# Post-norm decoder, two layers on eight cores: units in three segments, maxima on row halves, preparation moved into the second self attention

## The diff under test

- A unit is three equal segments of four chunks. In each, the chunks come first, with maxima of the next unit between them, then in the last segment the row and the query, then both pairs of values. The copy of a unit's context follows in the next unit.
- A matmul of the maxima contracts 64 rows instead of 128: it takes the queries' high part only, for two heads on different row halves of the array (`q_hl` rows 0 to 63, `q_odd` rows 64 to 127).
- The low-part copy of the queries (`q_hm`) is made by a DMA instead of VectorE; the reciprocal of the sums stays in PSUM; the context has two buffers.
- All 16 heads are prepared in the front (before: 14, and two in the opening between the first maxima).
- GpSimd splits the gate and up weights, three operations a piece, in the eight rounds of the second self attention. The late weights come in 8 loads that alternate with loads of heads.

```diff
+        SEGMENTS = PAIRS // 2
+        FIRST, SECOND = {0: (0, 1), 1: (3, 4)}, {0: (1, 3), 1: (4, 6)}
...
+        def unit_items(U):
+            items = []
+            for s in range(SEGMENTS):
+                n, g = U * NCH + 4 * s, U * PAIRS + 2 * s
+                items.append(("chunk", n, 0))
+                if s == 0 and U > 0:
+                    items.append(("context", U - 1, 0))
+                items.append(("chunk", n + 1, 0))
+                items += norms_of(U, s)
+                items += maxima_of(U + 1, *FIRST[s]) if s in FIRST else []
+                items += extras(U, s)
+                items += [("chunk", n + 2, 0), ("chunk", n + 3, 0)]
+                items += maxima_of(U + 1, *SECOND[s]) if s in SECOND else []
+                if s == SEGMENTS - 1:
+                    items += [("row", U + 1, 0)] if U + 1 < NU else []
+                    items += [("query", U + 2, 0)] if U + 2 < NU else []
+                items += [("pair", g, 0), ("pair", g + 1, 0)]
...
-        PREP_EARLY = 3 * (HX - 2)
+        PREP_EARLY = 3 * HX
...
-            prep = [("prep", n, 0) for n in range(PREP_EARLY, 3 * HX)]
-            items = ends[:1] + [("turn", 0, 0)] + late + prep[:1] + [("query", 0, 0)] + ends[1:] + prep[1:2]
-            for k in range(MAXIMA):
-                items += maxima_of(0, k, k + 1) + prep[2 + k:3 + k]
-            return items + [("row", 0, 0), ("query", 1, 0)] + [("chunk", 0, 0), ("chunk", 1, 0)]
+            items = ends[:1] + late[:1] + [("turn", 0, 0)] + late[1:] + [("query", 0, 0)]
+            items += maxima_of(0, 0, 2) + [("query", 1, 0)] + maxima_of(0, 2, MAXIMA)
+            return items + [("row", 0, 0)] + ends[1:]
...
-                "qT1": 1, "kT1": 1, "kT1_pause": 4, ("a1", 0, "scores"): 2, ("a1", 0, "turn"): 2, ("a1", 1, "scores"): 2,
+                "qT1": 1, "kT1": 1, "kT1_pause": 4,
...
-                        for s in range(2):
-                            h = 2 * heads + s
-                            last = mm(out[0:T, s, 0:hi - lo], q_hl[i % 2][:, h * T:(h + 1) * T], keyT_hi[j][:, lo:hi])
+                        for s, q in enumerate((q_hl[i % 2][0:LAT, :], q_odd[i % 2][LAT:P, :])):
+                            last = mm(out[0:T, s, 0:hi - lo], q[:, heads * T:(heads + 1) * T],
+                                      keyT_hi[j][s * LAT:(s + 1) * LAT, lo:hi])
...
-                    run(high, w, scale=WSCALE).then_inc(sem("w_high"), 1)
...
-                        V.scalar_tensor_tensor(out=low, in0=w, scalar=WSCALE, in1=high, op0=ALU.mult, op1=ALU.subtract)\
-                            .then_inc(sem("w_split"), 1)
...
-                        V.tensor_copy(q_hm[i % 2][0:LAT, :], q_hl[i % 2][0:LAT, :]).then_inc(sem("q_again"), 1)
...
+                    sp.dma_start(q_hm[i % 2][0:LAT, :], q_hl[i % 2][0:LAT, :]).then_inc(sem(f"q_again{i % 2}"), 16)
...
+            for n, (dst, src) in enumerate(late_loads):
                 sp.dma_start(dst, src).then_inc(sem("late_weights"), 16)
+                if early + n < HX:
+                    load_head(early + n)
...
+            def split_weights(n):
+                need(pool, "kT1_sb", SLOTS - 1)
+                pool.wait_ge(sem("late_weights"), 16 * len(late_loads))
+                high, low, w = split_piece(n)
+                G.tensor_scalar(w, w, WSCALE, 1.0, ALU.mult, ALU.mult).then_inc(sem("w_scaled"), 1)
+                pool.wait_ge(sem("w_scaled"), n + 1)
+                G.tensor_copy(high, w).then_inc(sem("w_high"), 1)
+                pool.wait_ge(sem("w_high"), n + 1)
+                G.tensor_tensor(low, w, high, ALU.subtract).then_inc(sem("w_split"), 1)
...
+                if (stage, slot) in SPLIT_AT:
+                    split_weights(SPLIT_AT[stage, slot])
```

More of the change, by code:

```diff
@@ L281, in decoder_kernel @@
         prob = [prob_ring[:, i, :, :] for i in range(4)]
-        drec = sb("drec", [P, HU])
         psums_of = [score_room[:, 2 * i:2 * i + 2, :] for i in range(2)]
-        ctxn = [b[0][:].rearrange("p n c t -> p (n c t)") for b in (expq, reluq)]
+        ctxn = [[b[i][:].rearrange("p n c t -> p (n c t)") for b in (expq, reluq)] for i in range(2)]
         xTf = sb("xTf", [P, DC, 2 * T], F16)
@@ L346, in decoder_kernel @@
                         (w_norm, a["L1_attn_w_norm"].to_broadcast([T, D]))]
-        late_loads = [(w_f1g[:], a["L1_ffn_w_gate"].rearrange("(c p) e -> p c e", p=P)),
-                      (w_f1u, a["L1_ffn_w_up"].rearrange("(c p) e -> p c e", p=P)),
-                      (w_f1d[:], a["L1_ffn_w_down"].rearrange("(c p) e -> p c e", p=P))]
+        late_loads = [(dst[:, c, :], a[name][c * P:(c + 1) * P, :]) for dst, name in
+                      ((w_f1g, "L1_ffn_w_gate"), (w_f1u, "L1_ffn_w_up")) for c in range(DC)]
+        late_loads += [(w_f1d[:, c:c + 2, :], a["L1_ffn_w_down"][c * P:(c + 2) * P, :].rearrange("(c p) e -> p c e", p=P))
+                       for c in range(0, FC, 2)]
         ROTATE_AT = [FRONT[FRONT.index(first) + n] for first in (("x0", H0 // HPB - 1, "turn"), ("a1", 0, "turn"))
@@ L431, in decoder_kernel @@
         MAXIMA = UH // 2 * NPIECE
-        MAX_AT = (0, 1, 3, 4, MAXIMA, MAXIMA, MAXIMA)
         def maxima_of(U, lo, hi):
[L435 to L443, removed]
-            j, u = divmod(U, UNITS)
[L445 to L457, removed]
@@ L459, in unit_items @@
-        def unit_items(g):
-            U, p = divmod(g, PAIRS)
-            j, u = divmod(U, UNITS)
[L464 to L487, removed]
@@ new lines, in maxima_of, with extras @@
+            return [("max", U, k) for k in range(lo, hi)] if U < NU else []
+        SEGMENTS = PAIRS // 2
+        FIRST, SECOND = {0: (0, 1), 1: (3, 4)}, {0: (1, 3), 1: (4, 6)}
+        ROTATE_SEGMENTS = range(2, 18, 2)
+        def extras(U, s):
+            j, u = divmod(U, UNITS)
+            extra = []
+            if s == 2 and U >= 1:
+                extra.append(("sums", U - 1, 0))
+            if j > 0:
+                full = j < SLOTS - 1
+                if (u, s) == (1, 0):
+                    extra += [("out", j - 1, 0), ("ln5", j - 1, 0)]
+                if (u, s) == (1, 2):
+                    extra.append(("flip", j - 1, 0))
+                if full and u == 2 and s < 2:
+                    extra += [("gate", j - 1, s), ("up", j - 1, s)]
+                if full and (u, s) == (2, 2):
+                    extra += [("down", j - 1, 0), ("final", j - 1, 0)]
+            if j < SLOTS - 1:
+                if (u, s) in KEYS_AT:
+                    extra.append(("keys", j + 1, KEYS_AT.index((u, s))))
+                if (u, s) == (2, 1):
+                    extra.append(("turn", j + 1, 0))
+            return extra
@@ new lines, in decoder_kernel, with norms_of @@
+        KEYS_AT = ((1, 0), (1, 1), (2, 0))
+        def norms_of(U, s):
+            j, u = divmod(U, UNITS)
+            if (u, s) == (1, 1) and j > 0:
+                return [("ln5_end", j - 1, 0)]
+            if (u, s) == (3, 0) and 0 < j < SLOTS - 1:
+                return [("final_end", j - 1, 0)]
+            return []
+        def unit_items(U):
[15 more added lines that the diff above has]
+                items += [("pair", g, 0), ("pair", g + 1, 0)]
+                if U * SEGMENTS + s in ROTATE_SEGMENTS:
+                    items.append(("rotate", 0, HALF * 4 + ROTATE_SEGMENTS.index(U * SEGMENTS + s)))
@@ L488, in unit_items @@
             return items
         SPLITS = 2 * DC * 2
-        SPLIT_AT = [u * PAIRS + p for u in range(UNITS) for p in (PAIRS - 2, PAIRS - 1)]
+        SPLIT_AT = {(("a1", n, "turn"), SLOTS - 1): n for n in range(SPLITS)}
         def split_piece(n):
@@ L498, in split_piece @@
             return [w_f1s[which][low][:, c, lo:hi] for low in range(2)] + [(w_f1g, w_f1u)[which][:, c, lo:hi]]
-        NORM_AT = {(0, 5): "ln5", (1, 0): "ln5_end", (2, 2): "final", (2, 4): "final_end"}
         def opening():
@@ L505, in opening @@
             ends = [("front_end", j, 0) for j in range(SLOTS)]
-            prep = [("prep", n, 0) for n in range(PREP_EARLY, 3 * HX)]
-            items = ends[:1] + [("turn", 0, 0)] + late + prep[:1] + [("query", 0, 0)] + ends[1:] + prep[1:2]
-            for k in range(MAXIMA):
-                items += maxima_of(0, k, k + 1) + prep[2 + k:3 + k]
-            return items + [("row", 0, 0), ("query", 1, 0)] + [("chunk", 0, 0), ("chunk", 1, 0)]
+            items = ends[:1] + late[:1] + [("turn", 0, 0)] + late[1:] + [("query", 0, 0)]
+            items += maxima_of(0, 0, 2) + [("query", 1, 0)] + maxima_of(0, 2, MAXIMA)
+            return items + [("row", 0, 0)] + ends[1:]
         def tail():
             i, j = SLOTS - 2, SLOTS - 1
-            return [("sums", NU - 1, 0), ("gate", i, 0), ("up", i, 0), ("out", j, 0), ("ln5", j, 0), ("gate", i, 1),
+            return [("context", NU - 1, 0), ("out_begin", j, 0), ("sums", NU - 1, 0), ("gate", i, 0), ("up", i, 0), ("out", j, 0), ("ln5", j, 0), ("gate", i, 1),
```

(79 more changed lines are left out.)

## The computation

```python
# x: (32, 100, 256); ctx_512: (32, 1444, 64)
x = layernorm(x + L0_attn(x))              # linear attention with a running sum
x = layernorm(x + L0_xattn(x, ctx_512))    # causal: 100 of the 1444 keys are seen
x = layernorm(x + L0_ffn(x))
x = layernorm(x + L1_attn(x))              # "second self attention": 32 heads, 8 groups, quantised weights
x = layernorm(x + L1_xattn(x, ctx_512))    # "second cross attention": all 1444 keys, below
x = layernorm(x + L1_ffn(x))               # (silu(x Wg) * (x Wu)) Wd, width 1024

def L1_xattn(hidden_q, kv_c):              # 16 heads, latent of 64
    q_big = einsum(hidden_q @ Wq.T, w_kc_q)
    kv_rope = kv_c * cos + rotate_half(kv_c) * sin
    scores = (q_big W_qr) (kv_rope W_kr).T          # per head, 100 x 1444
    ctx_c = softmax(scores) @ kv_rope               # per head, 100 x 64
    return (ctx_c w_kc_kv) @ Wo.T                   # summed over the heads
```

## Where the time went without the edit

| | before |
|---|---|
| median of 3 runs | 529.82 us (529.34 to 529.83) |
| the profiled execution: its own time | 532.67 us |
| the profiled execution: span of the slowest core | 530.9 us (cores 526.1 to 530.9) |
| TensorE busy | 483.3 us (91%) |
| VectorE busy | 339.5 us (64%) |
| GpSimd busy | 257.2 us (48%) |
| ScalarE busy | 231.1 us (44%) |
| the chain that ended last | PE 69%, DVE 11%, ACT 10%, issue 5% |

### Profiler output for the unedited kernel

How to read it: one execution, slowest core, us unless ns; L and a number is a source line. 1 busy time by engine, 2 the same in 40 slices (tenths; PEclk the granted TensorE clock), 3 DMA queues, 4 the chain that set the end, 5 groups by cost and what they waited for, 6 DMA issues and landing times.

```text
span 530.9 us, 10693 instructions; the slowest of 8 cores (526.1 to 530.9 us)
## 1 busy us (share of the span) xinstructions
PE 483.3 (91%) x4138; PEld 346.0 (65%) x4138; DVE 339.5 (64%) x655; ACT 231.1 (44%) x638; POOL 257.2 (48%) x253
## 2 busy tenths in 40 slices
PE   3989899897999999888999889999999999999995
PEld 2956568785777676655556556776667766666574
DVE  1486857467558677864678777658767587576142
ACT  1723443124445565323545564445544355354411
POOL 9055501124394430010787786519756277586601
PEclk9999999999999999986999999999999999999998
DMA  7960000002112221370000000000000000000000
GB/s 209 289 156 1 2 1 1 0 3 70 36 36 70 70 71 50 93 238 0 1 2 11 5 2 1 1 8 17 1 0 2 5 19 1 1 2 2 2 1 15
DMA packets 13756, 19.86 MB, mean 37 GB/s; under 512 B 2523, under 2 KB 9976, under 8 KB 13578
## 3 DMA queue, kind: packets, MB, share of 16 engines
q1 hardware_dynamic: 13706, 19.18, 12.7%
HBM read 18.20 MB, written 0.41 MB: 35 GB/s over the span
## 4 chain that ended last, share of the span: by engine, by line
PE 69%; DVE 11%; ACT 10%; issue 5%; POOL 2%; DMA 1%; SPq 0%; ACTq 0%; DVEq 0%; POOLq 0%
PE psum L634 66%; ACT prob_ring L1025 3%; ACT probsT L1025 2%; PE psum L732 2%; DMA a_bo<-in_L_attn_bo 1%; ACT parts L1025 1%; DVE xf_tok L1251 1%; DVE q_hl L1482 1%; DVE pmax L1491 1%; PE psum L674 1%; ACT q_hl L1025 1%; DVE stat L1243 1%; ACT out_w L1025 1%; PE psum L846 1%; DVE kblock L1426 0%
## 5 line engine op out<-in xcount | busy, mean ns | idle before, releaser
L1025 ACT ACTIVATE prob_ring<-psum 120x400 f32<-120x400 f32 (+2 forms) x224 | 100.7, 467 | 156.9 <-PE psum L634 155.2
L1645 POOL TENSOR_TENSOR scores<-scores,prob_ring 120x800 f32<-120x800 f32 x63 | 120.0, 1905 | 28.0 <-ACT prob_ring L1025 23.3
L1491 DVE TENSOR_REDUCE pmax<-psum 100x2 f32<-100x960 f32 (+1 forms) x96 | 108.0, 1156 | 25.6 <-PE psum L634 25.5
L634 PE MATMUL psum<-prob_ring,ctx_tok 120*64 120x200 f32 (+1 forms) x768 | 75.6, 339 | 0.0
L634 PE MATMUL psum<-q_hl,hid 128*120 128x400 f16 (+1 forms) x192 | 67.7, 352 | 6.9 <-ACT prob_ring L1025 2.3
L634 PEld LDWEIGHTS psum<-prob_ring,ctx_tok 120*64 120x64 f32 (+1 forms) x768 | 50.8, 136 | 20.9 <-issue 7.6
L634 PE MATMUL psum<-hid,q_hl 128*100 128x480 f16 (+1 forms) x192 | 56.8, 377 | 6.5 <-DVE pmax L1491 2.0
L634 PEld LDWEIGHTS psum<-q_hl,hid 128*120 128x120 f16 (+1 forms) x192 | 25.2, 131 | 40.0 <-ACT prob_ring L1025 20.3
L1645 POOL TENSOR_TENSOR scores<-prob_ring 121x800 f32<-121x800 f32 x16 | 30.1, 1884 | 43.7 <-ACT prob_ring L1025 43.4
L634 PE MATMUL psum<-q_hm,kblock 65*121 65x400 f16 (+1 forms) x144 | 48.0, 334 | 0.0
L634 PE MATMUL psum<-ones,ident_b 128*128 128x256 bf16 x296 | 43.3, 281 | 0.0
(11 more groups left out here) (187 smaller groups left out, 872.9 us busy)
## 6 DMA issues: line engine op xcount, KB each, us to landing
prob_ring<-in_head_w SPq DMA_DIRECT2D x16, 288.0 KB, 3.1
f_W<-in_L_ffn_W SPq DMA_DIRECT2D x2, 1024.0 KB, 11.1
prob_ring<-in_head_w SPq DMA_DIRECT2D x16, 96.0 KB, 3.2
ctx_tok<-in_ctx SPq DMA_DIRECT2D x4, 360.0 KB
a_weights<-in_a_weights SPq DMA_DIRECT2D x1, 1024.0 KB
prob_ring<-in_head_w SPq DMA_DIRECT2D x16, 64.0 KB, 3.2
f_W<-in_L_ffn_w_gate SPq DMA_DIRECT2D x1, 1024.0 KB, 7.7
a_weights<-in_L_ffn_w_up SPq DMA_DIRECT2D x1, 1024.0 KB, 10.6
```

The source lines that it names most:

```text
L634: return nc.tensor.matmul(out, lhsT, rhs, start=start, stop=stop)
L1025: return nc.scalar.activation(out, in_, func, **kw)
L1491: V.tensor_reduce(pmax[:, 2 * heads:2 * heads + 2, piece:piece + 1], w[0:T, :, 0:chunk_at((piece + 1) * CPIECE) - chunk_at(piece * CPIECE) ...
L1645: G.tensor_tensor(psums[0:K, :, :], old[0:K, :, :], prob[g % 4][0:K, :, :], ALU.add)\
```

## Forecast, written ahead of the run

TensorE was taken to set the pace in the second cross attention. Maxima -20, early units' idle time -4, opening -6, second self attention +5, new waits +4 made -21, so 509 us, 8 times in 10 between 496 and 524.

## Timing with the edit

The kernel now needs 5.1% more time.

The kernel with the change takes 557.95 us (median; 555.17 to 575.1) against 529.58 us for the kernel before on the same chip: a ratio of 1.0507, 95% interval 1.048 to 1.0535. It is slower by 5%; 509 us were forecast. Medians are of all runs, ratios only of those in which neither die ran longer at a lower clock and which were not far above the fastest.

A forecast was written before the change was run, and what follows sets the result against it.

The forecast's parts named there:

- the 21 forecast: Whole kernel: net gain in us, summed as -20 - 4 - 6 + 5 + 4 = -21, giving 509 us.
- the rival: Second self attention, from the experiments: two added heads and 24 GpSimd operations fill the stage at any clock; no chance given.
- the price of the second self attention: Second self attention: 5 us added, as GpSimd's first split waits for all late weights and key blocks wait behind it.
- The maxima: Second cross attention: paired matmuls on different row halves run side by side, 55 us to 27 at most; estimated gain 20.
- the group's 285 ns: Second cross attention: each maxima matmul was taken to cost 30.8 / 108 = 285 ns, 55 us for all 192.
- the gain of the values: Values' matmuls: 464 of 339 ns each take only 45.7 us, 98 ns apiece, as two fill different column halves.
- The idle time of the units: Early units of the second cross attention: TensorE gives up most idle time without the weight splitting, a 4 us gain.
- the new waits: Units of the second cross attention: three maxima of a segment share VectorE, 4 us added.
- The opening: Opening of the second cross attention: loses the last two heads, which stood between the maxima; 6 us gain.
- The half clock from 238 to 248 us: Opening: TensorE granted 0.50 and 0.55 there and idle for 1.17 of 5 us; basis of the 6 us gain.
- this case: Row halves not side by side and GpSimd stalling the second self attention some 15 us: 535 us; slower given 0.11.
- the 26 forecast: GpSimd in the second self attention: 24 added operations of 512 elements at about 1.1 us each, 26 us.

## Review

### Why the prediction was wrong

**The main cause.** The change opens three gaps of one to four microseconds on TensorE in the second self attention: a wait for ScalarE's load of the exponential's table, one for a key block that GpSimd holds back while it waits for the late weights, and one for VectorE's deferred write of a prepared head's low half. In or right behind a gap TensorE's granted clock fell from 1.00 to 0.50 and stayed there for tens of microseconds, some 110 us on the slowest core. One can hide the next: when one was mended, the clock fell at the next. Against the kernel before on the same chip, in ratios of time:

| kernel | time | ratio (95% interval) |
|---|---|---|
| the change | 557.95 us | 1.0507 (1.048 to 1.0535) |
| with the fillers around the exponential's table load back | 554.48 us | 1.0415 (1.0352 to 1.0478) |
| and GpSimd waiting for the gate and up weights alone | 542.23 us | 1.0176 (1.013 to 1.0223) |
| and a head's low half written at once, as before | 521.65 us | 0.9798 (0.977 to 0.9827) |

With the three mended, the rest of the change (segments, row halves, all heads and all splitting in that stage) is 2% faster than the kernel before: 10.8 us, half of the 21 forecast. That also refutes the rival, that the added heads and GpSimd's operations are too much for the stage: the first row of the second cross attention comes at 246.2 us in the mended kernel, 246.3 before the change, and 282.4 with it.

**The step that failed: the price of the second self attention.** The forecast put 5 us on it, as if a late key block cost its own delay; in the changed kernel the first row came 36.1 us later. It did see that GpSimd's first split waits for all late weights and holds the key blocks; it priced the wait and not the clock behind it: on the core where this gap came first, the clock fell to a granted 0.50 at a wait of 2.7 us. It put nothing on the three removed fillers and the moved preparation, by which TensorE waits 1.44 us behind the 1.28 us table load (0.56 us with the fillers back), nor on the deferred write of a head's low half, worth 20.6 us (542.23 us with it, 521.65 without). The fillers alone were not what covered the load: with only them taken out of the kernel before, TensorE did not wait there.

**The maxima: side by side, but nearly nothing gained.** 20 us were put on running the two matmuls of a pair (two heads by the same keys) on row halves of the array. They do start together, but TensorE's busy time in the units fell by 3.9 us in all (232.47 to 228.57), everything else that changed there included. The timeline shows why; first the changed kernel, then the kernel before (start of each in us):

```profile
405.62 0.33 PE L647 MATMUL psum<-q_hm,kblock 65*121 65x400 f16 x1
405.89 0.40 PE L647 MATMUL psum<-hid,q_hl 64*100 64x484 f16 x1
405.89 0.40 PE L647 MATMUL psum<-hid,q_odd 64*100 64x484 f16 x1
406.22 0.38 PE L647 MATMUL psum<-q_hl,hid 128*121 128x400 f16 x1
```

```profile
452.20 0.33 PE L634 MATMUL psum<-q_hm,kblock 65*120 65x400 f16 x1
452.37 0.57 PE L634 MATMUL psum<-hid,q_hl 128*100 128x484 f16 x2
452.78 0.33 PE L634 MATMUL psum<-q_hl,hid 128*120 128x400 f16 x1
```

From the start of the score matmul ahead to the start of the one behind, a pair alone takes 406.22 - 405.62 = 0.60 us after and 452.78 - 452.20 = 0.58 before. A full matmul of the pair takes half of 0.41 us (452.37 to 452.78), about 0.2, and that is what side by side saves. The switch into and out of row halves takes it back: 0.27 us ahead instead of 0.17, and 0.33 behind instead of about 0.2. The Trainium skill, "TensorEngine Tiling (Array Packing)", section "Tiling Modes", says that changing the tiling mode drains TensorE; the trace agrees, with these two distances. The forecast also read the group's 285 ns of busy time per matmul as its cost, where the trace has two in 0.41 us, and took the gain of the values, which run twelve in a row on column halves, for that of single pairs.

**The idle time of the units: the gain right, the new waits not seen.** 4 us were expected from taking the splitting out of the early units and 4 us were set against it for new waits. In the first four units TensorE's idle time fell from 5.1 us (of 60.6) to 1.25 (of 54.0), by 3.9; from the first to the last row it fell by 7.4 us, 10.0 to 2.6, and no new wait of any size came. The splitting and the new order of the units were not tried apart. So the units gained 11.3 us where the sum had 20 + 4 - 4 = 20.

**The opening: 6 us expected, not seen.** It was netted against 5 us on the stage before; in the kernel with the three gaps mended the two came to nothing (the first row at 246.2 against 246.3 us on the slowest cores, 241.7 against 242.0 on the quickest). How that splits was not tried apart. The half clock from 238 to 248 us, from which the 6 us were read, shows on two cores of the kernel before; core 3 was granted 1.00 there.

**The direction.** Slower was given 0.11, by two conditions together: no gain from row halves and a stall of 15 us. The first came near to true (3.9 us of 20 at most); the stalls were far shorter than that, and it was the clock that decided. The 535 us for this case also left out the forecast's own 4 us of new waits: -4 - 6 + 15 + 4 = +9 makes 539.

What stays open is why the half clock lasts 10 us in one place and 110 in another, and why the same wait brings it on some cores and not on others: behind the wait of 1.44 us seven of eight cores of the changed kernel fell, four of them for 7 to 17 us, while on the slowest, with TensorE busy for 112.52 of 114 us, the clock stayed at a granted 0.51.

### What to carry to other kernels

Before taking out fillers, moving work past them, or adding work or a wait to an engine that feeds TensorE, look in the stage for what they cover (a table load, a transfer, a write by another engine) and price the granted clock behind the gap, not the gap. Look at every core: the same wait took one core's clock and left another's. When the clock has fallen, mend all gaps of the stage before judging the rest of a change: here three had to go before its 2% came out. Do not count on row halves for single pairs between full-array matmuls, where nothing was gained here. Two pairs in a row did a little better: from neighbour to neighbour they took 0.81 us in 11 of 30 places, where nothing held up the second pair, and 0.97 in the median, against an estimated 0.99 for four full ones (0.17 + 2 times 0.41).

### What the runs showed of the hardware

A short VectorE operation between buffers in SBUF can wait for a pause of GpSimd. In the kernel before without its three fillers, eight key blocks ran on GpSimd without a break, and a VectorE operation whose median is 0.19 us took 7.22 us, ending as they ended (163.62 and 163.57 us); VectorE's reductions out of PSUM beside GpSimd's work kept their 0.56 us. TensorE then waited 3.65 us for VectorE, and this was the gap at which that kernel's clock fell. Timelines of VectorE and GpSimd in that run, core 3:

```profile
156.40 7.22 DVE L1280 TENSOR_TENSOR attn<-out_raw,rowsum 100x32 f32<-100x32 f32 x1
...
157.04 6.53 POOL L1565 TENSOR_TENSOR kblock<-expq,rows_sb 128x400 f16<-128x400 f16 x8
```

In the kernel before, with six blocks in a row, the same operation took up to 2.27 us and ended as they ended (161.39 and 161.35 us).

GpSimd's three operations of a split took 0.62, 0.61 and 1.15 us for 512 elements: those with one input cost half of that with two, so the 24 came to 19 us (8 times 2.38), not the 26 forecast from a row with two inputs.
